# Starting the second dynamic-filter layer in the middle of the image, with a mean computed from sums of the convolution's input

**Profiler page.** The page is one execution under the profiler, slowest core; times in us unless marked ns, Lnnn a source line. Parts: engine busy times, 40 slices in busy tenths (PEclk is TensorE's granted clock), DMA queues, the critical chain, the costliest instruction groups (busy, mean ns, idle before and its releaser), DMA issues.

```text
span 13786.3 us, 239034 instructions
## 1 busy us (share of the span) xinstructions
PE 11903.4 (86%) x63847; PEld 4285.1 (31%) x63847; DVE 11918.7 (86%) x14833; ACT 4261.8 (31%) x10849; POOL 11726.1 (85%) x6536
## 2 busy tenths in 40 slices
PE   6888988889888898888988889888898888989888
PEld 2332323323233232332323333233332333323333
DVE  7888898888988889888898888988889888888888
ACT  2332423324233242332423324233242332413323
POOL 6897988979888798887988879888798887988889
PEclk9998989999899999999989999899998999989999
DMA  3241422414224142241422314223142231412313
GB/s 67 58 109 48 111 55 59 108 48 111 54 64 103 48 112 53 65 100 50 115 49 70 96 50 113 50 70 96 50 112 50 74 92 51 114 47 77 90 53 85
DMA packets 1188828, 1043.57 MB, mean 76 GB/s; under 512 B 345010, under 2 KB 1088818, under 8 KB 1187378
## 3 DMA queue, kind: packets, MB, share of 16 engines
q1 hardware_dynamic: 1187378, 1026.78, 29.2%
HBM read 400.39 MB, written 471.86 MB: 63 GB/s over the span
## 4 chain that ended last, share of the span: by engine, by line
issue 42%; PE 32%; POOL 12%; DVE 10%; POOLq 1%; ACT 1%; DVEq 1%; DMA 0%; SPq 0%; ACTq 0%
POOL prod L445 12%; PE acc L883 11%; PE acc L953 10%; PE spread L904 7%; DVE prod L793 4%; DVE img_a L738 2%; PE p_chain L857 2%; DVE acc L793 2%; DVE spread L793 1%; POOLq L442 1%; PE p_chain L863 1%; PE p_norm L872 1%; DVE prod L712 1%; PE acc L921 0%; DMA img_b<-result 0%
## 5 line engine op out<-in xcount | busy, mean ns | idle before, releaser
L445 POOL TENSOR_TENSOR prod<-prod 128x768 f32<-128x768 f32 x6144 | 11357.7, 1851 | 2021.7 <-DVE prod L793 830.7
L793 DVE SCALAR_TENSOR_TENSOR prod<-img_a,cf,spread 128x768 f32<-128x768 f32 x5760 | 5612.4, 1009 | 491.0 <-PE spread L904 426.8
L904 PE MATMUL spread<-filters,wcopy 54*128 54x384 bf16 x20736 | 3582.8, 348 | 1031.9 <-DVE prod L793 721.7
L883 PE MATMUL acc<-prod,ident 128*128 128x384 f32 x9216 | 4314.0, 552 | 182.5 <-POOL prod L430 112.4
L793 DVE SCALAR_TENSOR_TENSOR prod<-img_b,cf,spread 128x768 f32<-128x768 f32 x3072 | 3010.6, 1010 | 513.2 <-PE spread L904 464.4
L953 PE MATMUL acc<-img_b,wconv 128*64 128x384 f32 (+1 forms) x19200 | 3018.4, 522 | 412.9 <-DVE img_a L738 334.5
L904 PEld LDWEIGHTS spread<-filters,wcopy 54*128 54x128 bf16 x20736 | 981.3, 93 | 5869.3 <-DVE prod L793 3069.8
L883 PEld LDWEIGHTS acc<-prod,ident 128*128 128x128 f32 x9216 | 1410.7, 192 | 1047.1 <-issue 740.5
L953 PEld LDWEIGHTS acc<-img_b,wconv 128*64 128x64 f32 (+1 forms) x19200 | 946.2, 142 | 1412.0 <-issue 1351.7
L485 ACT ACTIVATE parts<-p_norm 128x192 bf16<-128x192 f32 x1152 | 380.4, 330 | 3088.7 <-PE p_norm L867 3088.7
L480 ACT ACTIVATE parts<-p_norm 128x192 bf16<-128x192 f32 x1152 | 380.4, 330 | 2390.7 <-DVE p_norm L641 2386.4
(11 more groups left out here) (70 smaller groups left out, 5417.6 us busy)
## 6 DMA issues: line engine op xcount, KB each, us to landing
parts_dram<-parts SPq DMA_DIRECT2D x1152, 144.0 KB, 1.8
img_b<-result SPq DMA_DIRECT2D x1536, 96.0 KB, 2.2
y_dram<-img_a SPq DMA_DIRECT2D x384, 384.0 KB, 2.7
kept<-y_dram SPq DMA_DIRECT2D x384, 384.0 KB, 3.3
result_dram<-result SPq DMA_DIRECT2D x768, 192.0 KB, 2.7
img_a<-in_x SPq DMA_DIRECT2D x330, 384.0 KB, 5.4
filters<-parts_dram SPq DMA_DIRECT2D x2304, 40.5 KB
img_a<-in_x SPq DMA_DIRECT2D x30, 432.0 KB, 5.4
```

Source lines behind the costliest of these rows:

```text
L445: nc.gpsimd.tensor_tensor(out=total, in0=total, in1=prod[:, (SLOTS if ddf else SLOTS_0)[tap], :], op=ALU.add).then_inc(sum_step, 1)
L793: nc.vector.scalar_tensor_tensor(out=dst, in0=rows(source[ddf], i * ROWS + tap // 3, ROWS, tap % 3), scalar=cf[:, min(ddf, 1), tap:tap + 1 ...
L883: return nc.tensor.matmul(psum_rows(acc, 2 * chunk, 2), lhsT=ident[:], rhs=flat(prod[:, slot, chunk * CHUNK:(chunk + 1) * CHUNK]), start=F ...
L904: mm = nc.tensor.matmul(psum_rows(spread[(par + tap) % 2], 2 * chunk, 2), lhsT=wcopy[c, tap, :], rhs=flat(filters[c, par, :]), start=True, ...
```

**Starting point.**

- time, median of 3 runs: 13816.12 us (13793.36 to 13836.18)
- profiled execution: time, span: 13788.06 us, 13786.3 us
- PE busy: 11903.4 us (86%)
- DVE busy: 11918.7 us (86%)
- POOL busy: 11726.1 us (85%)
- ACT busy: 4261.8 us (31%)
- POOL, 6144 adds of a tile: 1851 ns each
- chain that ended last: issue 42%; PE 32%; POOL 12%; DVE 10%

**Reference program.**

```python
def ddf(x, ...):
    s = filter_norm_spatial(einsum('bchw,kc->bkhw', x, Ws) + bs)      # 9 filters for each pixel
    h = relu(x.mean(axis=(2, 3)) @ W1.T + b1)                         # needs the whole image
    cf = filter_norm_channel(h @ W2.T + b2)                           # 9 filters for each channel
    return sum(patch[t] * cf[:, :, t, None, None] * s[:, t:t + 1] for t in range(9))

y = x + conv3x3(leaky_relu(ddf0(x), 0.1)) + bc
out = y + ddf2(relu(ddf1(y)))
```

**Change tried.**

- The mean of the convolution's output isn't summed from the output. VectorE's leaky step accumulates the sum of its tile, and ScalarE sums the edge columns and rows (`columns`); with a small matrix made at the start (`bmat`, from the convolution's weights and ddf1's `w1`) VectorE makes the same `weighted` from them.
- ddf1 goes through its tiles in the order 14 to 23, then 0 to 13. Its first three tiles (`EARLY`) are done like ddf0's, with gathers and six adds on GpSimd and none in `acc`, while the last convolution groups run in `acc`.
- In ddf1's first tile (`SPLIT`) the taps run in the order 0, 2, 4 to 8, 1, 3. The products before tap 1 are made without the channel filters; these are computed in the middle of the tile. ScalarE then scales five of those products, and VectorE scales the other two within the gathers.
- The spatial filters of ddf1's first tiles are made in ddf0's last tiles, as inside a layer. The halo rows and the copies to DRAM move into ddf1's steps.

```diff
+START = 14
+EARLY = 3
+SPLIT = (1, 0)
+SPLIT_ORDER = (0, 2, 4, 5, 6, 7, 8, 1, 3)
+        def place(ddf, i):
+            return (i + START) % TILES if ddf == 1 else i
+        def alone(ddf, i):
+            return ddf == 0 or (ddf == 1 and i < EARLY)
...
     def step (GpSimd):
+                    if (ddf, i) == SPLIT and k:
+                        pool.wait_ge(scaled, im * (len(ADDED[0]) - 1) + k)
...
     ScalarE:
+            def scale_products(im):
+                act.wait_ge(cf_step, (im * DDFS + 1) * CF_STEPS + 8)
+                for tap in ADDED[0][1:]:
+                    slot = prod[:, SLOTS_0[tap], :]
+                    act.wait_ge(product_ready, (im * PER_IMAGE + TILES) * TAPS + SPLIT_ORDER.index(tap) + 1 + PRIMED)
+                    nc.scalar.activation(slot, slot, ACT.Copy, scale=cf[:, 1, tap:tap + 1]).then_inc(scaled, 1)
+            def columns(im, i, par):
+                act.wait_ge(leaky_done, im * TILES + i + 1 + PRIMED)
...
+                for side in range(2):
+                    op = nc.scalar.activation(junk[:, par, side, :].unsqueeze(2),
+                                              tile[:, :, side * (W - 1):side * (W - 1) + 1], ACT.Copy,
+                                              accum_out=stats[:, 1 + side, i:i + 1])
+                op.then_inc(columns_done, 1)
             def step(im, ddf, i, par, more, last_of=None):
                 if ahead(ddf, i, 2, more):
                     invert(m + 2)
                     round_high(m + 2)
+                if (ddf, i) == SPLIT:
+                    columns(im, TILES - 1, 1)
                 if ahead(ddf, i, 2, more):
                     round_middle(m + 2)
+                if (ddf, i) == SPLIT:
+                    deviation(im, 1)
+                    scale_products(im)
+                if ddf == 0 and i > 0:
+                    columns(im, i - 1, 1 - par)
...
     VectorE, leaky:
-                                                   op1=ALU.max).then_inc(leaky_done, 1)
+                                                   op1=ALU.max, accum_out=stats[:, 0, i:i + 1]).then_inc(leaky_done, 1)
     VectorE, conv_store:
                             op = nc.vector.scalar_tensor_tensor(out=y, in0=part, scalar=bconv[:, 0:1], in1=y,
-                                                                op0=ALU.add, op1=ALU.add,
-                                                                accum_out=y_sums[:, at:at + 1])
+                                                                op0=ALU.add, op1=ALU.add)
     VectorE, gather:
+                    if (ddf, i) == SPLIT:
+                        nc.vector.scalar_tensor_tensor(
+                            out=flat(dst), in0=flat(prod[:, slot, :]), scalar=cf[:, 1, tap - 1:tap],
+                            in1=psum_rows(spread[buf]), op0=ALU.mult, op1=ALU.add).then_inc(pair_ready, 1)
     VectorE, step:
+                            if split and tap == 1:
+                                for part in (channel_hidden, channel_terms, channel_raw, channel_variance,
+                                             channel_deviation, channel_inverse, channel_scale):
+                                    part(im, 1)
+                                dve.wait_ge(cf_step, (im * DDFS + 1) * CF_STEPS + 8)
+                            if split and tap not in PAIRED:
+                                nc.vector.tensor_tensor(out=dst, in0=patch, in1=psum_rows(spread[buf]),
+                                                        op=ALU.mult).then_inc(product_ready, 1)
...
+                            if pos == 0 and (ddf == 0 and i >= 4 or ddf == 1 and i <= EARLY):
+                                conv_store((ddf * TILES + i - 3) % GROUPS)
+                            if split and pos == 3:
+                                leaky(TILES - 1, 1)
+                            if split and pos == 5:
+                                mean(im, 1)
+                                channel_weigh(im, 1)
-                    if ddf == 0:
-                        conv_store(GROUPS - 3)
-                        leaky(TILES - 1, 1)
-                        for k in (GROUPS - 2, GROUPS - 1, 0):
-                            conv_store(k)
     TensorE, step:
-                        if ddf == 0 and tap in by_tap and i >= 3:
-                            group(i - 2, by_tap[tap])
+                        if pos in by_tap and (ddf == 0 and i >= 3 or ddf == 1 and i < EARLY):
+                            group((ddf * TILES + i - 2) % GROUPS, by_tap[pos])
     TensorE, image_body:
-                    if ddf == 0:
-                        for k in (GROUPS - 2, GROUPS - 1, 0):
-                            group(k, whole)
-                        pe.wait_ge(conv_stored, (im + 1) * GROUPS + PRIMED)
-                        filt(base + TILES, 1, 0)
-                        variance(base + TILES)
```

More of the change, by code:

```diff
@@ L79 @@
 SLOTS_0 = {0: 2, 2: 3, 3: 3, 4: 4, 5: 5, 6: 6, 7: 7, 8: 8}
-ADDS = tuple(len(a) for a in ADDED)
+START = 14
+EARLY = 3
+SPLIT = (1, 0)
+SPLIT_ORDER = (0, 2, 4, 5, 6, 7, 8, 1, 3)
+STATS = 10
 SEED = 8
@@ L209, in ddf_stack_kernel, with order, adds, pairs_summed @@
         cf_std_step = sem("cf_std_step")
-        stored = [sem(f"stored{i}") for i in range(2)]
-        def added(im, ddf, i=0):
-            return im * (TILES * sum(ADDS)) + (TILES * sum(ADDS[:ddf]) + SUM_PRIMED) + i * ADDS[ddf]
+        weigh_step = sem("weigh_step")
+        columns_done = sem("columns_done")
+        wsum_psum = sem("wsum_psum")
+        summed_prep = sem("summed_prep")
+        scaled = sem("scaled")
+        stored = [sem(f"stored{i}") for i in range(2)]
+        def place(ddf, i):
+            return (i + START) % TILES if ddf == 1 else i
+        def alone(ddf, i):
+            return ddf == 0 or (ddf == 1 and i < EARLY)
+        def order(ddf, i):
+            return SPLIT_ORDER if (ddf, i) == SPLIT else range(TAPS)
+        def adds(ddf, i):
+            return ADDED[0] if alone(ddf, i) else ADDED[ddf]
+        def added(im, ddf, i=0):
+            before = sum(len(adds(d, j)) for d in range(DDFS) for j in range(TILES) if (d, j) < (ddf, i))
+            return im * sum(len(adds(d, j)) for d in range(DDFS) for j in range(TILES)) + (before + SUM_PRIMED)
+        def pairs_summed(im, ddf, i):
+            return im * (2 * (TILES + EARLY)) + (2 * (ddf * TILES + i) + PRIMED)
+        def freed(im, ddf, i, slot):
+            last = (ddf, i - 1) if i else ((ddf - 1) % DDFS, TILES - 1)
+            taken = [None if tap == RESIDUAL else (SLOTS_0 if alone(*last) else SLOTS)[tap] for tap in adds(*last)]
+            return added(im, ddf, i) - len(taken) + taken.index(slot) + 1 if slot in taken else None
+        def convolved(im, t):
+            return im * GROUPS + (t + 1 if 0 < t < TILES - 1 else GROUPS) + PRIMED
         def rows(img, r, count, dv):
@@ L271, in _ @@
         def _(sp):
-            for primed in (normed_ready, product_ready, tile_done, leaky_done, low_ready, conv_stored, residual_added, x_in,
+            for primed in (normed_ready, product_ready, tile_done, leaky_done, low_ready, conv_stored, residual_added, columns_done, x_in,
                            pair_ready, *stored, *paired):
@@ L339, in image_body, with halo @@
                 tiles(sp, ddf0_step, opened=True)
-                pair_rows(TILES - 1, 1)
                 def keep(i):
[L345 to L356, removed]
+                    t = place(1, i)
+                    sp.wait_ge(conv_stored, convolved(im, t))
+                    sp.dma_start(flat(y_dram[:, t * TILE:(t + 1) * TILE]),
+                                 rows(img_a, t * ROWS + 1, ROWS, 1)).then_inc(y_out, 16)
+                def halo(img, signal):
                     sp.dma_start(img[0:C, (HROWS + 1) * PITCH + 1:(HROWS + 1) * PITCH + 1 + W],
@@ L360, in image_body @@
                                  img[0:C, HROWS * PITCH + 1:HROWS * PITCH + 1 + W]).then_inc(signal, 16)
[L361 to L364, removed]
+                for i in range(TILES):
+                    place_parts(im, TILES + i + 1)
+                    if i == 0:
+                        pair_rows(TILES - 1, 1)
+                    if i == EARLY + 1:
+                        sp.wait_ge(conv_stored, (im + 1) * GROUPS + PRIMED)
+                        halo(img_a, halo_a)
+                    if i == (1 - START) % TILES + 1:
+                        sp.wait_ge(tile_done, finished(im, 1) + i)
+                        halo(img_b, halo_b)
+                    write_parts(im, TILES + i + 2)
+                    keep(i)
                 def store(i, par):
@@ L434, in step @@
                 total = prod[:, par, :]
-                for k, tap in enumerate(ADDED[ddf]):
+                m = im * PER_IMAGE + ddf * TILES + i
+                own = alone(ddf, i)
+                for k, tap in enumerate(adds(ddf, i)):
                     if tap == RESIDUAL:
@@ L509, in finish @@
```

(173 more changed lines are left out.)

101 lines of the change are left out of this document (48 added, 53 removed).

**Forecast.** GpSimd was taken as full in the second layer and idle 38.22 us before it; starting products at once, less three dearer tiles, saves 20 us for each of 16 images, 320 us: 13,495 us, range 13,390 to 13,620.

**Effect.** The kernel now needs 3.6% more time.

The changed kernel takes 14316.95 us (median of 4 runs, 14298.56 to 14327.62), the kernel before 13818.09 us (4 runs): ratio 1.0361, 95% interval 1.0341 to 1.0381. It is 3.6% slower, about 31 us for each of the 16 images, where 2.3% faster was forecast.

The account below looks back on a forecast made before the run.

Parts of the forecast that it names:

- before, 24 tiles end near 1533; after, near 1513; 20 us for each of 16 images: Second layer, GpSimd: 24 tiles from 1303.04 before; after, six adds end near 1311, then 21 tiles at 9.6 us; 320 us saved.
- The way to a slower kernel that was named: Second layer's first tiles: in-order waits, ScalarE scaling five products first, starve following tiles by 24 us an image; 13,880 us; slower 0.03.
- The gain at the passage: Between first and second layer: GpSimd's 38.22 us idle shortens as products start at once; 20 us an image gained.
- three dearer tiles: Second layer's first three tiles: six GpSimd adds, 11.1 us; VectorE an estimated 14 us a tile, the first 18 us.
- A tile of the second layer: Second layer, GpSimd full (14.45 of 15 us): five adds of 1.851 us were said to make 9.6 us a tile.
- the rest costs nothing: Edge-column sums go to ScalarE, which has room; accumulation moved from stores to the leaky step costs VectorE nothing net.

**Why the prediction was wrong.**

The main cause: the change puts a wait into the third layer. From the second tile on, VectorE's first product of a tile waits until GpSimd has done all six adds of the tile before, because a helper that the change introduced looks up a buffer that doesn't exist (`None`) among the buffers that those adds read, and the last of the six, the residual add, stands there as `None`. A tile takes 12.63 instead of 10.41 us. With this wait alone taken out of the changed kernel it takes 13477 us, 2.3% less than the 13785 us of the kernel before on that chip; with this wait alone put into the kernel before, that takes 14669 us, 6.4% more.

- **The forecast of 13,495 us rested on "before, 24 tiles end near 1533; after, near 1513; 20 us for each of 16 images", and nothing outside this stretch was in the sum. This is the step that failed.** It took the third layer as untouched, since the change names only the first and second. But the change rewrote the rule by which VectorE waits for buffers, for all three layers. The missing term is the wait, which measured 52 us an image, more than twice the gain.
- **The way to a slower kernel that was named, in-order waits in the second layer's first tile that starve the tiles after it, was the wrong one.** In the trace of the changed kernel, at the second image, ScalarE's five scalings take 4.24 us from 1305.71, and GpSimd begins at 1309.74 and runs through the following tiles with gaps of at most 0.17 us. The slow time that was named with it (13,880 us) was also far below the one measured.
- **The gain at the passage was right.** The passage between first and second layer was to become shorter by starting the second layer's products at once, for the price of three dearer tiles. GpSimd's idle time there fell from 38.7 to 11.5 us, and its second layer grew from 226.3 to 230.4 us, for three tiles of six adds (3 x 1.85 = 5.6 us more): 23 us an image, where 20 was forecast. VectorE's first tile took 17.3 us (1292.29 to 1309.58; 18 forecast), the next two 13.1 and 13.3 us (14 forecast). A tile of the second layer was taken as 9.6 us, named as five adds of 1.851 us; those alone are 9.26 us, and 226.3 / 24 is 9.4.
- **That the rest costs nothing was nearly right.** ScalarE took the edge sums on; without the wait it is busy 256 us longer in all and VectorE 71 us. But the first layer became 4 us an image longer (324.2 to 328.4 us without the wait) and the third 1 us (258.6 to 259.8). Most of the 4 us stands before the first layer's second tile, where GpSimd waits 7.8 us instead of 4.0 (means of 14 images); what TensorE does there is in the last part. So in the traces the 23 became 17 us an image without the wait; by the medians it is 13785 - 13477 = 308 us, divided by 16, 19.3. That this comes so near the 20 that were forecast is in part luck: 3 us more at the passage stand against some 5 us lost elsewhere.
- **Why a wait of one tile cost so much.** GpSimd is what bounds the third layer (14.4 us busy of 15 before), and it kept its pace only because VectorE was up to 6 us ahead. The wait closes a ring: VectorE waits for GpSimd's last add, then GpSimd stands still for 2.18 us until VectorE has made its first two products. VectorE's recorded waits for that add (621 us, in 277 of the 368 tiles) are less than the 832 us that it cost. It is GpSimd's idle time that counts: its gaps between the tiles of a third layer grew from 1.8 us in all in the kernel before to 50.8 us in the changed kernel, 23 gaps of about 2.2 us, and its gap to the next image from 5.5 to 8.9 us (means of the images).

The Trainium skill (Perfetto Trace Analysis, Optimization Strategy) says that a gap which repeats over a stretch, on the engine that should be full, can mean too few buffers. The gap is here, 2.18 us in each tile, but no buffer was missing: it went away with the wait, and no buffer was added.

The lower granted clock of TensorE comes with the wait, and it is not what made the tiles long. Its mean is 0.893 in the changed kernel's profiled run and 0.89 in the kernel before with the wait put in, 0.925 in the kernel before and in the changed kernel with the wait taken out. But in the changed kernel the 63 tiles of the third layer during which it stayed at 2.4 GHz took 12.62 us, the other 305 took 12.69 us on average; in the kernel before a tile at 2.4 GHz took 10.42 us. One fall in the changed kernel's third layer: in the 5 us from 1630 TensorE was busy for 2.58 us, at 2.4 GHz, and in the next 5 us the granted clock was 0.55, a mixture of the levels 1.2 and 2.4 GHz. Over the whole run TensorE's idle time ahead of the filter copies was 1695.9 us, where it was 1031.9 us before and 1154.1 us with the wait taken out.

**What to carry to other kernels.**

When a change replaces hand-written waits by a computed rule, list the rule's waits for every stage, the untouched ones too, and compare them one by one with the old ones. A placeholder such as `None` that two tables share for different things makes a wait that leaves every value right and shows only in the time. And price each new wait by the engine that bounds that stage: how far ahead of it the waiting engine used to run is what the wait takes away.

**What the hardware showed that was not expected.**

TensorE's program is a loop over the images, and its body begins with the second tile of the first layer. Fifteen images pass through the body and the last stands behind the loop, so it turns back 14 times. At that place TensorE stands idle while it waits for nothing that the profile shows ("issue"), 14 times. Its line in the waits (us in total, times, longest) of the kernel before:

```profile
PE spread L904 <- issue: 41.7, 14, 3.3
```

and of the changed kernel without the wait:

```profile
PE spread L1027 <- issue: 92.3, 14, 6.9
```

That is 3.0 us a turn before and 6.6 us after, 3.6 us more. GpSimd's wait ahead of the same tile grew by about as much, from 4.0 to 7.8 us, so the stall fits most of what the first layer grew; that it is the cause was not tested. The Trainium skill (Runtime: NRT & Kernel Launch, Instruction fetch mechanics) says that a taken branch to instructions outside the window that is held must fetch them before it goes on. A stall at each of the 14 turns agrees with that. Why it doubled, with fewer matmuls (63291 in all instead of 63847), no run here shows.
